# Norm and weight products ahead of the adjacency blocks, three degrees taken directly from the fp32 adjacency, two low parts on GpSimd

**Profile.** How to read it: one execution, slowest core, us unless ns; L and a number is a source line. 1 busy time by engine, 2 the same in 40 slices (tenths; PEclk the granted TensorE clock), 3 DMA queues, 4 the chain that set the end, 5 groups by cost and what they waited for, 6 DMA issues and landing times.

```text
span 93.7 us, 3108 instructions; the slowest of 8 cores (92.1 to 93.7 us)
## 1 busy us (share of the span) xinstructions
PE 86.1 (92%) x1272; PEld 73.6 (79%) x1272; DVE 57.4 (61%) x228; ACT 40.0 (43%) x84; POOL 20.7 (22%) x52
## 2 busy tenths in 40 slices
PE   0998699879996999999999999999999999999990
PEld 0334267759873999999999849868999999999990
DVE  2360769998977956698989856413496095504211
ACT  6000678795755930164102279489264063300000
POOL 2000415533500399840002008124000000000000
PEclk9999999999999999999999999999999999999999
DMA  1879999972000000000000000000000000000331
GB/s 39 234 202 274 318 303 321 332 251 60 8 0 0 0 7 0 0 10 0 0 10 0 0 0 10 0 0 0 7 0 0 7 0 0 7 0 0 88 93 51
DMA packets 3326, 6.16 MB, mean 66 GB/s; under 512 B 368, under 2 KB 1648, under 8 KB 3312
## 3 DMA queue, kind: packets, MB, share of 16 engines
q1 hardware_dynamic: 3312, 5.97, 21.2%
HBM read 5.44 MB, written 0.52 MB: 64 GB/s over the span
## 4 chain that ended last, share of the span: by engine, by line
PE 67%; DMA 15%; DVE 8%; SPq 6%; issue 1%; ACT 0%
DMA A<-in_adj_dram 15%; PE psW L532 9%; PE psW L535 8%; PE psW L533 8%; DVE ATl L777 5%; PE psT L535 5%; PE psT L533 5%; PE psT L532 5%; PE psY L532 4%; SPq L205 4%; PE psY L535 4%; PE psY L533 4%; PE psY L547 2%; PE psY L553 1%; PE psY L548 1%
## 5 line engine op out<-in xcount | busy, mean ns | idle before, releaser
L535 PE MATMUL psW<-Zl,ATh 128*128 128x128 f16 x132 | 24.0, 219 | 0.0
L532 PE MATMUL psW<-Zh,ATh 128*128 128x128 f16 x132 | 24.0, 219 | 0.0
L533 PE MATMUL psW<-Zh,ATl 128*128 128x128 f16 x132 | 24.0, 219 | 0.0
L532 PEld LDWEIGHTS psW<-Zh,ATh 128*128 128x128 f16 x132 | 12.9, 98 | 0.1
L535 PEld LDWEIGHTS psW<-Zl,ATh 128*128 128x128 f16 x132 | 12.9, 98 | 0.1
L533 PEld LDWEIGHTS psW<-Zh,ATl 128*128 128x128 f16 x132 | 12.9, 98 | 0.0
L535 PE MATMUL psT<-Zl,ATh 128*128 128x128 f16 x72 | 12.5, 219 | 0.0
L533 PE MATMUL psT<-Zh,ATl 128*128 128x128 f16 x72 | 12.5, 219 | 0.0
L532 PE MATMUL psT<-Zh,ATh 128*128 128x128 f16 x72 | 12.5, 219 | 0.0
L777 DVE SCALAR_TENSOR_TENSOR ATl<-A,scale,ATh 128x640 f16<-128x640 f32 (+3 forms) x16 | 12.0, 760 | 0.0
L474 PE MATMUL psW<-idle_src,ident_bf 128*128 128x512 bf16 x30 | 9.7, 462 | 2.6 <-ACT ident_bf L346 2.6
(11 more groups left out here) (194 smaller groups left out, 206.1 us busy)
## 6 DMA issues: line engine op xcount, KB each, us to landing
A<-in_adj_dram SPq DMA_DIRECT2D x6, 512.0 KB, 10.5
A<-in_adj_dram SPq DMA_DIRECT2D x4, 256.0 KB, 13.9
x_in<-in_x_dram SPq DMA_DIRECT2D x2, 256.0 KB, 3.1
out_dram<-result SPq DMA_DIRECT2D x8, 64.0 KB, 1.6
w_in<-in_L_gnn_weight_dram SPq DMA_DIRECT2D x1, 448.0 KB, 14.5
w_in<-in_L_gnn_Ws_dram SPq DMA_DIRECT2D x1, 192.0 KB, 7.1
bias_b<-in_L_gnn_bias_dram SPq DMA_DIRECT2D x1, 64.0 KB, 14.1
```

What stands on the lines that cost most here:

```text
L532: nc.tensor.matmul(y_tile(p, t), h, z[:, k, :], start=first, stop=False)
L533: nc.tensor.matmul(y_tile(p, t), l, z[:, k, :], start=False, stop=False)
L535: last = nc.tensor.matmul(y_tile(p, t), h, zl[:, k, :], start=False, stop=(k == M - 1 and (p != 2 or t % 2 == 1)))
```

**Timings so far.**

- time of the kernel, median of 3 runs: 95.37 us (95.22 to 99.06)
- span of the profiled execution, slowest core: 93.7 us (cores 92.1 to 93.7); its own time on the device is not on the page
- TensorE busy: 86.1 us (92%)
- VectorE, ScalarE, GpSimd busy: 57.4, 40.0, 20.7 us
- TensorE busy in 20 to 28 us, 28 to 36 us: 7.43 of 8, 7.23 of 8
- TensorE busy in 36 to 50, 50 to 70, 70 to 80 us: 14.00 of 14, 20.00 of 20, 10.00 of 10
- granted TensorE clock: 1.00 in each of these stretches
- the chain that ended last: PE 67%, DMA 15%, DVE 8%, SPq 6%

**Computes.**

```python
h = relu(layernorm(x))
A = adj * (1 - eye); deg = A.sum(1)
L = -(dinv[:, None] * A * dinv[None, :])        # dinv = deg ** -0.5, 0 where deg is 0
Tx1 = L @ h; Tx2 = 2 * L @ Tx1 - h
x = x + h @ W0[0] + Tx1 @ W0[1] + Tx2 @ W0[2] + bias
h = relu(layernorm(x))
x = x + sum over k of parts[k] @ W1[k]           # parts: h, adj@h, adj^2@h, adj^3@h, and the last three once more
```

**Modification.**

- The norm, the transposes and many products with the first layer's weights come ahead of the adjacency work in the queues; the weights' Gram matrix moves from the end of the loads to behind the transposes. The second half of `h` is made on VectorE instead of ScalarE. All filler matmuls but the first sixteen go.
- The degrees of blocks 5, 6 and 7 are taken by fp32 matmuls of the unscaled block (diagonal zeroed by GpSimd in `A32z`) with a column of fp32 ones; those of blocks 0 to 4 stay as they were.
- The low parts of blocks 6 and 7 move from VectorE to GpSimd, in two operations each (scale, then subtract). Block 7's scale and high part are made behind the first right-hand side's splits instead of before the degrees.
- Of blocks 6 and 7 the upper half of the tiles is loaded first.

```diff
 ROOT_BYTE = 94.9
 HEAD = 5
-BATCHES = ((0,), (1,), (2,), (3,), (4,), (5,), (6,), (7, 8))
+DIRECT = 5
+POOLED = 6
+WEIGHTS = 8
+ORDER = (0, WEIGHTS, 1, 2, 3, 4, 5, 6, 7)
+LEAST_DIRECT = 2.0 ** -60
...
-                for a in range(2):
+                for a in (1, 0):
                     sp.dma_start(A32[:, r, a * Q:(a + 1) * Q, :].rearrange("p k i -> p (k i)"),
-                                 adj_t[r][:, a * Q:(a + 1) * Q, :].rearrange("p k i -> p (k i)")).then_inc((adj_half[r - M + 2], adj_landed[r])[a], 16)
+                                 adj_t[r][:, a * Q:(a + 1) * Q, :].rearrange("p k i -> p (k i)")).then_inc((adj_landed[r], adj_half[r - M + 2])[a], 16)
...
+            def zero_direct(r):
+                if r >= M - 2:
+                    pool.wait_ge(adj_half[r - M + 2], 16)
+                else:
+                    pool.wait_ge(adj_landed[r], 16)
+                zero_diagonal(A32z[:, r - DIRECT, :], A32[:, r, r, :], zeroed)
+
+            def pooled_lo(r):
+
+                pool.wait_ge(adj_landed[r], 16)
+                pool.wait_ge(scaled, place(r) + 1)
+                if r > POOLED:
+                    pool.wait_ge(at_lo_pool, r - POOLED)
+                nc.gpsimd.tensor_scalar(A32s[:, :, :], A32[:, r, :, :], scale[:, r:r + 1], 1.0, ALU.mult,
+                                        ALU.mult).then_inc(pool_scaled, 1)
+                pool.wait_ge(pool_scaled, r - POOLED + 1)
+                pool.wait_ge(at_hi, r + 1)
+                nc.gpsimd.tensor_tensor(ATl[:, r, :, :], A32s[:, :, :], ATh[:, r, :, :],
+                                        ALU.subtract).then_inc(at_lo_pool, 1)
...
-            for r in range(M - 1):
+            for r in range(4):
                 zero_hi(r)
-                if r == M - 3:
-                    pool.wait_ge(adj_landed[M - 1], 16)
-                    zero_diagonal(A32z[:, :], A32[:, M - 1, M - 1, :], zeroed)
                 zero_lo(r)
-
-            pool.wait_ge(z_lo, M)
+            zero_direct(5)
+            zero_hi(4)
+            zero_direct(6)
+            zero_lo(4)
+            zero_direct(7)
+            zero_hi(5)
+            zero_lo(5)
+            zero_hi(6)
+            pooled_lo(6)
+            zero_lo(6)
             pool.wait_ge(w1_landed, 16)
             for k in range(3):
                 nc.gpsimd.tensor_tensor(wcat[1][:, k, :], wcat[1][:, k, :], wcat[1][:, k + 4, :], ALU.add).then_inc(w1_ready, 1)
+            zero_hi(7)
+            pooled_lo(7)
+            zero_lo(7)
...
             deviation(0, slice(0, M))
-            adjacency_hi(0)
-            normalise(0, x_in, range(3, 6))
-            adjacency_hi(1)
+            normalise(0, x_in, range(5, M))
             transposed(0, psW[2])
-            adjacency_hi(2)
-            normalise(0, x_in, range(6, 7))
-            adjacency_hi(3)
-            normalise(0, x_in, range(7, M))
-            adjacency_hi(4)
-            transposed(1, psW[3])
+            for r in range(5):
+                adjacency_hi(r)
+            g_to_sbuf(0)
             adjacency_hi(5)
+            g_to_sbuf(1)
             adjacency_hi(6)
-            adjacency_hi(7)
-            g_to_sbuf(0)
-            g_to_sbuf(1)
-            last_diagonal_hi()
-            act.wait_ge(root_in_ready, 1)
+            act.wait_ge(root_in_ready, 2)
             nc.scalar.activation(root[:, :], root_in[:, :], ACT.Sqrt).then_inc(root_ready, 1)
+            hw_to_sbuf(0)
+            hw_to_sbuf(1)
             act.wait_ge(z_scale, 1)
             for k in range(M):
                 act.wait_ge(g_copied, k // Q + 1)
                 split_hi(0, k, G[:, k, :], zw0[:, k:k + 1])
-            for i in range(Q):
-                hw_to_sbuf(i)
+            adjacency_hi(7)
+            hw_to_sbuf(2)
+            hw_to_sbuf(3)
...
+            def direct_tiles(r, ks, first=False):
+
+                for k in ks:
+                    nc.tensor.matmul(deg_ps[:, r:r + 1], A32[:, r, k, :], ones_32[:, :],
+                                     start=(first and k == ks[0]), stop=False)
+
+            def direct_diagonal(r):
+
+                pe.wait_ge(zeroed, r - DIRECT + 1)
+                nc.tensor.matmul(deg_ps[:, r:r + 1], A32z[:, r - DIRECT, :], ones_32[:, :], start=False,
+                                 stop=True).then_inc(degrees, 1)
...
             keep_clock_up(psW[0], 16)
             adjacency_gram(0)
-            keep_clock_up(psW[0], 2)
-            batch_total(0)
-            keep_clock_up(psW[0], 4)
+            pe.wait_ge(xn_first, 1)
+            norm_transposes(0, psW[2])
+            block_total(0)
+            pe.wait_ge(xn_second, 1)
+            pe.wait_ge(xn_act, 3)
+            norm_transposes(1, psW[3])
+            pe.wait_ge(w0_ready, 2)
+            gram_of([wcat[0][:, i, :] for i in range(NB[0])], gram_ps(WEIGHTS)).then_inc(gram, 1)
+            first_products(0)
+            first_products(1)
+            block_total(WEIGHTS)
+            first_products(2)
+            first_products(3)
             adjacency_gram(1)
-            keep_clock_up(psW[0], 3)
-            batch_total(1)
-            pe.wait_ge(xn_first, 1)
-            pe.wait_ge(xn_act, 1)
-            norm_transposes(0, psW[2])
-            keep_clock_up(psW[0], 1)
+            pe.wait_ge(hT_second, 1)
+            second_product(0)
+            block_total(1)
+            second_product(1).then_inc(hw_done, 1)
+            first_products(4)
             adjacency_gram(2)
-            keep_clock_up(psW[0], 2)
-            batch_total(2)
-            keep_clock_up(psW[0], 2)
-            pe.wait_ge(w0_ready, 2)
-            first_products(0)
+            second_product(2)
+            block_total(2)
+            second_product(3).then_inc(hw_done, 1)
+            first_products(5)
             adjacency_gram(3)
             split_degrees(0)
-            batch_total(3)
-            first_products(1)
+            block_total(3)
+            first_products(6)
+            first_products(7)
             adjacency_gram(4)
             split_degrees(1)
-            batch_total(4)
-            first_products(2)
-            first_products(3)
+            block_total(4)
+            second_product(4)
             adjacency_gram(5)
-            pe.wait_ge(xn_act, 5)
-            norm_transposes(1, psW[3])
-            batch_total(5)
             split_degrees(2)
-            adjacency_gram(6)
-            gram_of([wcat[0][:, i, :] for i in range(NB[0])], gram_bank(M)).then_inc(gram, 1)
+            block_total(5)
+            direct_tiles(5, (0, 1, 2, 3, 4, 6, 7), True)
+            direct_diagonal(5)
+            gram_head(6)
+            gram_rest(6)
             split_degrees(3)
-            batch_total(6)
-            second_product(0)
-            adjacency_gram(7)
+            block_total(6)
+            direct_tiles(6, (4, 5, 7, 0, 1, 2, 3), True)
+            direct_diagonal(6)
             split_degrees(4)
-            first_products(4)
-            batch_total(7)
-            first_products(5)
-            first_products(6)
-            first_products(7)
-            split_degrees(5)
-            second_product(1).then_inc(hw_done, 1)
-            second_product(2)
-            split_degrees(6)
-            second_product(3).then_inc(hw_done, 1)
-            split_degrees(7)
-            second_product(4)
+            pe.wait_ge(adj_half[1], 16)
+            direct_tiles(7, (4, 5, 6), True)
+            gram_head(7)
+            pe.wait_ge(adj_landed[7], 16)
+            direct_tiles(7, (0, 1, 2, 3))
+            direct_diagonal(7)
+            gram_rest(7)
             second_product(5).then_inc(hw_done, 1)
+            pe.wait_ge(scaled, 8)
+            second_product(6)
             pe.wait_ge(f_col, 1)
             nc.tensor.matmul(f_ps, ones_bf[:, :], squares_bf[:, 1:2, 1], start=True, stop=True).then_inc(f_sum, 1)
-            second_product(6)
+            second_product(7).then_inc(hw_done, 1)
 
             for t in (0, 1):
                 product(0, t, [0])
-            second_product(7).then_inc(hw_done, 1)
+            block_total(7)
...
-            batch_maximum(0)
-            dve.wait_ge(consts, 7)
-            batch_scale(0)
+            dve.wait_ge(consts, 8)
             norm_factors(0, slice(0, M))
             dve.wait_ge(ln_shift, 1)
-            normalise(x_in, range(0, 3), xn_first)
-            batch_maximum(1)
-            batch_scale(1)
+            normalise(x_in, range(0, 4), xn_first)
+            normalise(x_in, range(4, 5), xn_second)
+            block_maximum(0)
+            block_scale(0)
+            block_maximum(WEIGHTS)
+            transposed_second()
+            block_scale(WEIGHTS)
+            block_maximum(1)
+            block_scale(1)
...
-            batch_maximum(7)
             adjacency_lo_rest(5)
-            batch_scale(7)
-            adjacency_lo_head(6)
-            adjacency_lo_rest(6)
-            dve.wait_ge(scaled, len(BATCHES))
```

(160 more changed lines are left out.)

9 lines of the change are left out of this document (4 added, 5 removed).

**After the run.** Run time went up by 6.9%.

The changed kernel takes 101.75 us (median of 5 runs, 101.39 to 103.11) against 95.26 us for the kernel before on the same chip: 1.069 times as long, with a 95% interval of 1.066 to 1.073. It is slower by 6.5 us. Some runs are longer whatever the kernel, as one of the kernel before at 98.69 us, in which two cores had a mean clock of 0.947; each ratio in this text leaves such runs out and compares with the kernel before on the same chip.

A forecast was written before the change was run, and what follows sets the result against it. TensorE's unbroken work was taken to bound the kernel, so an earlier first product sets the gain: root_in 1.5 us earlier, held by GpSimd's low parts to about 1.2 us against 95.26 us, giving 94.1 us, range 92.5 to 96.3.

The forecast's parts named there:

- What bounds the kernel: TensorE, never idle from 36 to 80 us: the end moves only by what the adjacency products start earlier.
- What leaves the path: Before the first product: block 7's scale and splits leave the path to its degree; root_in 1.5 us earlier.
- the sum for this queue: TensorE from block 5's landing (18.4): grams, splits 2 to 4 and fp32 matmuls, about 7.5 us, root_in at about 25.9.
- the price at full clock: The 24 one-column fp32 degree matmuls on TensorE: 0.2 us each, 4.8 us in all.
- the work that was moved ahead: Ahead of the adjacency work: the norm delays the first scale by some 0.3 us, which the landings absorb.
- a lower clock: Smaller risk on TensorE as fillers go and one-column matmuls come in; no time or separate chance given.
- the limit that was forecast: GpSimd's low parts, 5 to 6 us each, end near 39.5 us and hold the gain to about 1.2 us.
- VectorE would stretch GpSimd's low parts: Strongest opposing case: low parts beyond 8 us each, products 6 and 7 wait some 3 us, about 98 us; no separate chance.

The follow-up runs named there:

- early degrees: 128 columns of ones, with degrees of blocks 5 to 7 from the bf16 upper halves of the fp32 adjacency, against the kernel before: 97.90 us, 1.028 times.

**Why the prediction was wrong.**

**The main cause.** The kernel was forecast at 94.1 us and took 101.75, against 95.26 before. The main cause is the 24 one-column fp32 matmuls that now make three of the degrees, and what the clock did in them: the granted clock fell from 2.4 to 1.2 GHz there and stayed down for 10 to 14 us on all eight cores (worked out from their mean clocks of 0.948 and 0.931). With 128 columns of ones in place of one, in the same number of matmuls, the clock stayed at full through that stretch, the degrees were ready (root_in, VectorE's first step on them) 2.9 us sooner, and the kernel took 99.08 us. With six filler matmuls ahead of the first product as well, no core lost its clock and it took 98.45 us: 1.036 times the kernel before in place of 1.069, so the clock is half of the loss. The other half, some 3.2 us, is not the clock's: even at full clock the degrees come 1.1 us later than in the kernel before, GpSimd's low parts cost 1.0 us, and some 1.1 us were not taken apart.

**What bounds the kernel: right.** The prediction said that TensorE is busy from the first product to the end, so that the time follows from when that product starts. It does for the most part: the first product starts 5.2 us later and the span is 6.4 us longer (means of the cores).

**What leaves the path: right, but replaced by something longer.** Block 7's scale and low part did leave the path to the degrees, and the wait that took their place was TensorE's queue: VectorE sat idle for 5.70 us ahead of root_in until the last fp32 matmul. The step that failed is the sum for this queue: 7.5 us of TensorE's work from 18.4 us on, with the fp32 matmuls at 0.2 us each, so that root_in comes at 25.9 us. It came at 31.50 on the slowest core. Three terms were too small.

The first and largest is the clock, which stood in the sum at nothing: at half clock an fp32 matmul took about 0.44 us, and root_in came 3.1 us later on the slowest core than with 128 columns of ones at full clock (28.36 us). The second is the price at full clock, 0.235 us (fourteen records in 1.65 us, two to a matmul), which makes 0.8 us on the 24. It could have been nearer from the rows: six records of fp32 weight loads had taken 0.76 us, 0.25 us for each pair. The Trainium skill, "TensorE: Matmul & The Clock Gate", section "Weight-path perf modes", says that fast weight load is not used for fp32 weights; the trace agrees, with 0.118 us a record here against seven 16-bit loads in 0.28 us.

The third is the work that was moved ahead. The prediction let it delay the first scale by 0.3 us and the landings of the blocks absorb that. On the slowest core TensorE waited 1.8 us for the norm's output, and for no landing behind block 0's. Block 5's Gram matrix, TensorE's first step on that block, began 1.2 us later, still at full clock (timelines of the slowest cores, the kernel before and the changed one):
```profile
18.46 0.62 PE L434 MATMUL psT<-A 128*128 128x128 bf16 x8
...
19.68 0.62 PE L456 MATMUL psY<-A 128*128 128x128 bf16 x8
```
By the means of the cores it began at 18.05 us before, at 19.10 in the changed kernel and at 19.14 with 128 columns; from there to root_in it is 8.5, 11.6 and 8.6 us. So at full clock that stretch is 0.1 us longer than in the kernel before, and by these rows most of the 1.2 us by which root_in is then later than before (27.8 against 26.6, where 1.5 sooner was forecast) is the later start; the order of the norm was not tried by itself. On the slowest core with 128 columns root_in is 2.5 us behind the forecast: 1.3 for the start (19.71 us), 0.8 for the price, and 0.3 not traced. That the matmuls fill the stretch is shown too: with the same degrees taken from the upper halves in bf16 root_in came at 24.4 us, 3.4 us sooner than with fp32.

**The clock: named, and priced as a small risk.** The prediction spoke of a lower clock as the fillers go and one-column matmuls come in, and gave it no time. The two causes that it joined were parted by the runs. With the fourteen fillers back ahead of 16 us and the one-column matmuls kept, the clock fell all the same and the kernel took 103.77 us. With the fp32 matmuls kept in number and given 128 columns, it did not fall there. So it is the one-column matmuls, as they follow one another here; how few columns, or how long a run of them, it takes was not tried. TensorE's busy share told nothing of it: it was 8.40 of 8.40 us between 23.0 and 31.4 us, all at half clock. The same page of the Trainium skill, section "The HAM clock gate", gives 1.2 and 2.4 GHz as the clock's two states, the lower one for an idle engine. The two levels agree with the trace; here it fell in a stretch that the profile shows as busy, while with the cheap bf16 degrees it fell in or right behind an idle one.

**GpSimd: the limit that was forecast did not exist, and another one did.** The prediction scaled small GpSimd operations to 5 to 6 us for a low part, and let block 7's, ready near 39.5 us, hold the gain to 1.2 us. The terms that it lists make 37.7 us at most (24.4, two low parts of 6 and 1.3), so the limit does not follow from them either. Measured are 1.11 and 2.14 us, 3.2 together; block 7's was there at 41.5 us and its product began at about 46, without a wait. The prediction feared that VectorE would stretch GpSimd's low parts; the rows show GpSimd holding up VectorE. With the clock held, moving the two low parts back to VectorE took the kernel from 98.45 to 97.46 us. With early degrees an eight-column VectorE product started just behind GpSimd's subtraction and took 2.10 us, as long as the subtraction's 2.12, where it had taken 0.16 in the kernel before. The Trainium skill, "SBUF — State Buffer", section "Who interferes with whom", says that a VectorE instruction with two inputs in SBUF contends with a GpSimd instruction that reads SBUF, that the lock on the shared ports is exclusive, and that issue order decides who blocks; this pair of rows agrees. In the changed kernel itself the subtraction had ended before root_in, and these small steps took 0.16 to 0.17 us. There the 1.1 us more between root_in and the first product hold 0.93 us in which VectorE waited for a small matmul that stood in TensorE's queue behind weight products at half clock.

**The rest.** Behind the first product the changed kernel needs 1.2 us more. Part of it is the first products, which ran at half clock up to 36.6 us (1.8 us on the slowest core, by which I estimate 0.9 lost); part is VectorE beside GpSimd's sums of `x` and bias, which ran from 33 to 41 us in the kernel before and now end at 49.6 us. The rows of the changed kernel (timeline of VectorE, slowest core):
```profile
44.64 0.47 DVE L996 TENSOR_SCALAR zrow<-dinv,c 128x8 f32<-128x8 f32 x1
...
46.96 1.80 DVE L850 SCALAR_TENSOR_TENSOR Zl<-R,zrow,Zh 128x128 f16<-128x128 f32 x4
```
The same two steps took 0.28 and 1.13 us on the slowest core of the kernel before. That this is GpSimd's doing was read from the traces and not tried by itself. With the clock held and the low parts back on VectorE the kernel is still 2.5% slower than before; by the mean spans 1.1 us of that is the later root_in, 0.5 us the way from there to the first product, in which the added fillers and block 7's maximum now stand, and 0.6 us lies behind it.

**What to carry to other kernels.**

A column sum taken by matmuls with a single column of ones cost its weight loads here, not its columns: count them in the type in which they are loaded (0.235 us for an fp32 tile), and give the engine more columns where they are free, as 128 columns took no longer than one. Before a delay is written off as absorbed by loads, look whether the engine behind them waits for them at all. Read the granted clock beside TensorE's busy share wherever a change brings in a long run of narrow matmuls; a row of nines in the busy share hid half clock here. Before long operations go to GpSimd, look at what VectorE does beside them: small steps on the critical path can wait for all of the long one.

**What the runs showed of the hardware.**

- In the one-column fp32 matmuls the clock fell while TensorE was shown as busy (7.92 of 8 us between 20 and 28 us); with 128 columns, and TensorE busy 7.91 of 8 us there, it did not.
- fp32 degree matmuls with 1 and with 128 columns were issued equally fast at full clock, fourteen records of weight loads in 1.65 us.
- GpSimd's operations of 1024 elements took far less than eight times those of 128: 1.11 us against 0.30 for the scaling (eight times is 2.4), 2.12 against 0.43 for the operation with two inputs (3.4).
